# Moving U and its products into the MLP, one reciprocal per elimination step, and input normalization on ScalarE

### What is the reference?

```python
# x: (16, 128, 144), cond: (16, 144); 16 heads of 9; all float32
ada = silu(c) @ W_ada + b_ada
shift_msa, scale_msa, gate_msa, shift_mlp, scale_mlp, gate_mlp = split(ada, 6)
h = layernorm(x) * (1 + scale_msa) + shift_msa
x = x + gate_msa * attention(h, W_qkv, b_qkv, W_proj, b_proj)   # full softmax, 16 heads
h = layernorm(x) * (1 + scale_mlp) + shift_mlp
x = x + gate_mlp * (gelu(h @ W_fc1 + b_fc1) @ W_fc2 + b_fc2)    # 144 -> 576 -> 144

U, _ = qr(P)                       # P: (144, 64)
R = expm(A)                        # A: 16 antisymmetric 64x64 matrices from silu(cond) @ W.T + b
z = x @ U
x = x + (z @ R - z) @ U.T
```

### What does the change do?

U and (R - I) U^T are made during the MLP instead of at b = 16 and 17. The pivot of an elimination step is written into PSUM beside the next pivot, so that one reciprocal serves both. The input is normalized on ScalarE as x * rstd + shift, with shift = -mean * rstd from GpSimd. The third elimination step of b = 0, 1, 10 and 12 to 15 is issued ahead of the generator's products. The products of stages MATRIX, MATRIX + 1 and ODD go to bank 4. The first four second normalizations are spread over b = 12 to 14, and a Gelu of one column stands on ScalarE at b = 17.

```diff
+            def shifts(first, last):
+
+                pool.wait_ge(s_rstd1, first // 2 + 1)
+                mean = mv[:, first:last, 0:1].rearrange("p b a -> p (b a)")
+                link(nc.gpsimd.tensor_tensor(shift[:, first:last], mean, rstd[:, first:last], ALU.mult))
+                nc.gpsimd.tensor_scalar(shift[:, first:last], shift[:, first:last], -1.0, None, ALU.mult).then_inc(s_rstd1, 1)
+
             pool.wait_ge(k_fill, 3)
             inverse_roots(0, 4, s_var1, 1, s_rstd1)
+            shifts(0, 4)
...
-                link(nc.gpsimd.tensor_tensor(root[:, at], rec[:, at], mhalf[:, 0:1], ALU.pow))
+                link(nc.gpsimd.tensor_tensor(root[:, at], rec[:, k, 0:1], mhalf[:, 0:1], ALU.pow))
...
+            def normalized(b):
+
+                wait(act, s_xnT, b)
+                act.wait_ge(s_rstd1, 2 * (b // 4) + 2)
+                nc.scalar.activation(xn[:, :], x_all[:, b, :], ACT.Identity, bias=shift[:, b:b + 1],
+                                     scale=rstd[:, b:b + 1]).then_inc(s_xn, 1)
...
             def products_copied():
 
                 act.wait_ge(s_Mp, 1)
-                for n in range(4):
-                    nc.scalar.activation(M_all[:, 2 * n:2 * n + 2, :].rearrange("p s c -> p (s c)"), bank[n][:, 0:2 * C],
-                                         ACT.Copy).then_inc(s_M, 1)
+                for p in range(2):
+                    nc.scalar.activation(M_all[:, NQ * p:NQ * p + NQ - 1, :].rearrange("p s c -> p (s c)"),
+                                         bank[(7, 4)[p]][:, 0:(NQ - 1) * C], ACT.Copy).then_inc(s_M, 1)
+                act.wait_ge(s_Mp, 2)
...
+                    nc.scalar.activation(M_all[:, NQ * p + NQ - 1, :], bank[3 - p][:, 0:C], ACT.Copy).then_inc(s_M, 1)
...
+                if b == B + 1:
+                    nc.scalar.activation(scrap[:, :], mtwo[:, :], ACT.Gelu_apprx_tanh).then_inc(s_table, 1)
...
-                if only(b, B + 1):
-                    products_copied()
...
+                if normalizing(b):
+                    normalized(b + 2)
...
-                    got_rec = lk.mark(nc.vector.reciprocal(rec[:, kk], bank[7][:, kk]))
                 if B:
+                    wait(dve, s_root, k)
+                    got_sign = lk.mark(TS(cB[:, :], bkk, 0.0, nroot2[:, j], ALU.is_ge, ALU.mult))
                     wait(dve, s_zm, k)
                     got_c = lk.mark(STT(c[:, :], bkk, cG[:, j], zm[:, :], ALU.mult, ALU.subtract))
-                    wait(dve, s_root, k)
-                    got_sign = lk.mark(TS(cB[:, :], bkk, 0.0, nroot2[:, j], ALU.is_ge, ALU.mult))
+                    lk.need(got_sign)
+                    link(STT(bank[7][:, 3 * RD:3 * RD + 1], cB[:, :], root[:, j], bkk, ALU.add, ALU.subtract))
+
+
+
+                first, last = (0 if G else 1), (2 if B else 1)
+                pivots = bank[7][:, k:3 * RD + 1:3 * RD - k][:, first:last]
+                got_rec = lk.mark(nc.vector.reciprocal(rec[:, k, first:last], pivots))
+                lk.need(got_rec)
                 if G:
-                    lk.need(got_rec)
-                    got_cG = lk.mark(TS(cG[:, kk], Z[:, kk], rec[:, kk], negmask[:, kk], ALU.mult, ALU.mult))
+                    got_cG = lk.mark(TS(cG[:, kk], Z[:, kk], rec[:, k, 0:1], negmask[:, kk], ALU.mult, ALU.mult))
                 if B:
-                    lk.need(got_sign)
-                    got_pivot = lk.mark(STT(w[:, :], cB[:, :], root[:, j], bkk, ALU.add, ALU.subtract))
+                    got_cB = lk.mark(STT(cB[:, :], c[:, :], rec[:, k, 1:2], cG[:, j], ALU.mult, ALU.add))
                 if G:
                     lk.need(got_cG)
                     cols = columns_left(k)[0]
                     STT(Z[:, cols], bank[7][:, cols], cG[:, kk], Z[:, cols], ALU.mult, ALU.add).then_inc(s_Gstep, 1)
                 if B:
-                    lk.need(got_pivot)
-                    link(nc.vector.reciprocal(w[:, :], w[:, :]))
-                    link(STT(cB[:, :], c[:, :], w[:, :], cG[:, j], ALU.mult, ALU.add))
+                    lk.need(got_cB)
                     cols = columns_left(k)[1]
                     STT(Z[:, cols], bank[7][:, cols], cB[:, :], Z[:, cols], ALU.mult, ALU.add).then_inc(s_Bstep, 1)
...
-                    if q == 2 and b == HALVES:
-                        halves_joined(0)
...
-                    if q == 1 and b == B + 1:
-                        U_copied()
...
-                        transposed_E()
                         normalized_again(4)
-                        normalized_again(5)
+                        sums_of_diagonals()
...
-                    if q == 2 and normalizing(b):
-                        normalized(b + 2)
                     if q == 3 and closing(b):
                         gated(b - 2)
-                    if q == 3 and b == B - 2:
-                        for j in range(4):
-                            normalized_again(j)
+                    if q == 3 and B - 4 <= b < B - 1:
+                        normalized_again(b - B + 4)
+                    if q == 1 and b == B - 2:
+                        normalized_again(3)
                     if q == 3 and b == B:
-                        scaled_UT()
                         more_squarings_then_R()
+                        normalized_again(5)
...
+                if Q == 1:
+                    transposed_E()
+                if Q == 2:
+                    U_copied()
                 for j in range(4):
                     if Q >= 1:
+                        if Q == 1 and j == 2:
+                            scaled_UT()
...
-                product(5, Bm, oddL).then_inc(s_high, 1)
+                pe.wait_ge(s_QT, b + 2)
+                product(4, Bm, oddL).then_inc(s_high, 1)
...
-                    matrices_T(A0, 5, s_LTp)
+                    pe.wait_ge(s_QT, b + 2)
+                    matrices_T(A0, 4, s_LTp)
...
-                pe.wait_ge(s_UT, 2)
-                pe.wait_ge(s_oT, 2 * B - 2)
                 asked = pe.value_load(flag[0:1, 0:1])
                 with pe.If(asked > 0):
+                    pe.wait_ge(m_h2, 4)
+                    pe.wait_ge(s_oT, 2 * B - 2)
...
+            def U_parts(part):
                 if part == 0:
-                    pe.wait_ge(s_Bstep, RD - 1)
-                    pe.wait_ge(m_h2, 4)
+                    pe.wait_ge(s_Gstep, RD - 1)
+                    pe.wait_ge(m_gT, 6)
...
                 if b == B + 1:
-                    products()
+                    pe.wait_ge(s_ldm, 16 * (7 + 2 * FK))
+                    pe.wait_ge(s_E, 2 * B)
+                    fc1_main(0, 0)
                 if prepares(b):
                     qkv(b + 1)
                 if weighing(b):
                     scores_T(b - 1, 0)
                 step(b, 1, heads_back if closing(b) else None)
                 if b == B + 1:
-                    pe.wait_ge(s_ldm, 16 * (7 + 2 * FK))
-                    fc1_main(0, 0)
+                    fc1_main(0, 1)
...
+                third_first = within(b, 0, ENTRIES - 1) or b == HALVES or squaring(b)
+                if third_first:
+                    step(b, 2)
                 generator_stage(b)
-                if b == B:
-                    U_parts(b, 0)
-                step(b, 2)
+                if not third_first:
+                    step(b, 2)
+                if weighing(b) and third_first:
+                    scores_T(b - 1, 1)
                 if closing(b):
                     bank5_read(b)
                     normalized_T(b - 2)
                 if b == B + 1:
-                    fc1_main(0, 1)
-                if weighing(b):
+                    fc1_main(0, 2)
+                if weighing(b) and not third_first:
                     scores_T(b - 1, 1)
-                if b == B:
-                    U_parts(b, 1)
                 step(b, 3, projection if closing(b) else None)
                 if b == B:
                     more_squarings()
-                    U_parts(b, 2)
...
+            def products(n):
+
+                if n == 0:
+                    pe.wait_ge(s_R, 1)
+                    pe.wait_ge(s_UT, 2)
+                    pe.wait_ge(m_hT, B)
+                    pe.wait_ge(m_gT, 5 * NQ - 4)
+                else:
+                    pe.wait_ge(m_gT, 5 * NQ)
+                for c in (range(NC - 2) if n == 0 else range(NC - 2, NC)):
                     for p in range(2):
                         own, half, Q = slice(64 * p, 64 * p + 64), slice(64 * (c % 2), 64 * (c % 2) + 64), c // 2
-                        ins = mm(bank[2 * p + Q // 2][half, C * (Q % 2):C * (Q % 2) + C], Xm[own, c, :], UT[own, :],
-                                 start=True, stop=True)
+                        dst = bank[(7, 4)[p]][half, C * Q:C * Q + C] if n == 0 else bank[3 - p][half, 0:C]
+                        ins = mm(dst, Xm[own, c, :], UT[own, :], start=True, stop=True)
                 ins.then_inc(s_Mp, 1)
...
+                if Q == 2:
+                    pe.wait_ge(s_UT, 2)
```

(72 more changed lines are left out.)

10 lines of the change are left out of this document (removed).

### Where does the old version spend its time?

How to read it: one execution, slowest core, us unless ns; L and a number is a source line. 1 busy time by engine, 2 the same in 40 slices (tenths; PEclk the granted TensorE clock), 3 DMA queues, 4 the chain that set the end, 5 groups by cost and what they waited for, 6 DMA issues and landing times.

```text
span 312.7 us, 8833 instructions
## 1 busy us (share of the span) xinstructions
PE 276.1 (88%) x3215; PEld 200.8 (64%) x3215; DVE 213.2 (68%) x948; ACT 129.6 (41%) x274; POOL 103.7 (33%) x298
## 2 busy tenths in 40 slices
PE   2897969888999979999999898989787799999995
PEld 1766444665767766676777757777675454765983
DVE  6128485788898888999977836767768445932543
ACT  2123334445545544555446225554434146250321
POOL 7412231432323532355423223323124118840000
PEclk9999899999999999999999859999979689999999
DMA  7928000000000000000000000000000000000013
GB/s 210 249 62 302 4 7 6 11 9 9 3 2 2 2 1 2 2 4 3 2 2 3 0 2 2 3 2 3 2 2 1 2 2 0 3 1 2 0 39 114
DMA packets 9779, 8.44 MB, mean 27 GB/s; under 512 B 2064, under 2 KB 9334, under 8 KB 9608
## 3 DMA queue, kind: packets, MB, share of 16 engines
q1 hardware_dynamic: 9380, 7.11, 8.0%
q10 hardware_dynamic: 356, 0.75, 0.8%
HBM read 6.40 MB, written 1.20 MB: 24 GB/s over the span
## 4 chain that ended last, share of the span: by engine, by line
PE 71%; DVE 20%; issue 5%; ACT 2%; ACTq 1%; DVEq 0%
PE banks L1469 6%; PE banks L1630 5%; PE banks L1359 5%; PE banks L1395 5%; PE banks L1614 5%; PE banks L1364 5%; PE banks L1209 4%; PE banks L1360 4%; PE banks L1423 4%; PE banks L1407 4%; PE banks L1473 4%; DVE qstk L984 3%; PE banks L1433 2%; DVE cB L929 2%; PE banks L1444 2%
## 5 line engine op out<-in xcount | busy, mean ns | idle before, releaser
L406 POOL TENSOR_TENSOR root<-rec,mhalf 128x1 f32<-128x1 f32 x63 | 34.4, 545 | 143.0 <-DVE Z L925 142.9
L984 DVE TENSOR_REDUCE qstk<-banks 128x8 f32<-128x1024 f32 x32 | 38.9, 1217 | 3.5 <-PE banks L1395 3.4
L910 DVE RECIPROCAL rec<-banks 128x1 f32<-128x1 f32 x63 | 10.3, 164 | 40.0 <-PE banks L1473 36.6
L545 ACT ACTIVATE E<-banks 128x1024 f32<-128x1024 f32 x32 | 32.8, 1024 | 8.0 <-PE banks L1407 7.8
L1469 PE MATMUL banks<-Z,ident 128*128 128x65 f32 x126 | 26.1, 290 | 10.2 <-DVE Z L931 9.7
L1469 PEld LDWEIGHTS banks<-Z,ident 128*128 128x128 f32 x126 | 19.8, 196 | 19.5 <-issue 12.1
L1407 PEld LDWEIGHTS banks<-QM,KT 32*128 32x128 f32 x512 | 17.4, 187 | 15.4 <-issue 15.4
L1395 PE MATMUL banks<-KT,QT 32*128 32x128 f32 x512 | 24.1, 304 | 1.7 <-DVE wskT L711 1.6
L1407 PE MATMUL banks<-QM,KT 32*128 32x128 f32 x512 | 23.4, 297 | 2.2 <-issue 2.2
L1473 PE MATMUL banks<-Z,ident 128*128 128x64 f32 (+62 forms) x126 | 23.4, 265 | 0.4 <-DVE Z L931 0.4
L1395 PEld LDWEIGHTS banks<-KT,QT 32*128 32x128 f32 x512 | 17.9, 192 | 7.9 <-issue 7.9
(11 more groups left out here) (255 smaller groups left out, 625.7 us busy)
## 6 DMA issues: line engine op xcount, KB each, us to landing
gates<-gates_dram SPq DMA_DIRECT2D x1, 2304.0 KB, 8.6
x_all<-in_x_dram SPq DMA_DIRECT2D x4, 288.0 KB, 6.0
out_dram<-x_all SPq DMA_DIRECT2D x8, 144.0 KB, 2.0
wskew<-in_L_cond_W_dram SPq DMA_DIRECT2D x4, 283.5 KB
A<-v SPq DMA_DIRECT2D x63, 4.0 KB
wada<-in_L_cond_W_ada_dram ACTq DMA_DIRECT2D x1, 432.0 KB
wfc1a<-in_L_cond_W_fc_dram SPq DMA_DIRECT2D x1, 288.0 KB
wfc2a<-in_L_cond_W_fc_dram SPq DMA_DIRECT2D x1, 288.0 KB
```

Source lines behind the costliest of these rows:

```text
L406: link(nc.gpsimd.tensor_tensor(root[:, at], rec[:, at], mhalf[:, 0:1], ALU.pow))
L545: nc.scalar.activation(E[:, g, :, :, :].rearrange("p r j t -> p r (j t)"), scored(g), ACT.Exp).then_inc(s_E, 1)
L984: nc.vector.tensor_reduce(qstk[b % 2][:, 8 * g:8 * g + 8, D:D + 1].rearrange("p (j r) a -> p r (j a)", r=4), scored(g).rearrange("p r (j m ...
```

### How fast was the old version?

| | |
|---|---|
| median time | 312.27 us |
| time of the profiled execution | 314.51 us |
| its span, first to last instruction | 312.7 us |
| TensorE matmuls (PE) busy | 276.1 us |
| VectorE (DVE) busy | 213.2 us |
| ScalarE (ACT) busy | 129.6 us |
| GpSimd (POOL) busy | 103.7 us |
| mean granted TensorE clock | 0.962 |
| 236 to 254 us: PE busy, clock | 14.21 of 18 us, 0.81 |
| 270 to 285 us: PE busy, clock | 15.00 of 15 us, 1.00 |
| chain that ended last | PE 71%, DVE 20%, issue 5%, ACT 2% |

### Faster or slower?

Faster: a run takes 4.5% less time than it did.

| | before | after |
|---|---|---|
| median, in the same comparison | 312.8 us (10 runs) | 300.87 us (10 runs, 298.52 to 304.78) |
| ratio | | 0.9551, 95% interval 0.950 to 0.9601 |
| profiled execution | 314.51 us, span 312.7 | 298.51 us, span 296.7 |
| mean TensorE clock of it | 0.962 | 0.992 |
| PE / DVE / ACT / POOL busy | 276.1 / 213.2 / 129.6 / 103.7 us | 267.5 / 205.6 / 135.8 / 106.3 us |

The forecast time was 302 us. The ratio and its interval come from the executions within 1.5% of the fastest of their kernel (298.8 us after, 312.8 us before), while the medians in the table are of all ten, and these stand as 0.962 to 1.

The account below looks back on a forecast made before the run. TensorE was taken to bound the kernel, held back by VectorE at elimination steps. Gains of 5.5, 2.5, 5.5, 0.5, 1.5 and 0.5 less 2.7, 0.7, 0.5 and 2.0 made 10.1 us: 302 us, between 297 and 307.5.

Parts of the forecast that it names:

- TensorE bounds it, and VectorE holds it back at the elimination steps: Whole kernel: TensorE busy 276.1 of 312.7 us; VectorE, 213.2 us busy, delays it where elimination steps separate TensorE work.
- The third step ahead of the generator's products: Batches 0, 1, 10, 12 to 15: VectorE's chain runs under matmuls; half of 9.7 us plus queue wait, 5.5 us gained.
- The second normalizations spread, with the clock behind them: Four normalizations in a row from 222.52 spread over three batches; the slower clock behind them should shrink: 2.5 us gained.
- U and its products out of batches 16 and 17: Around batches 16 and 17: 2.1 us wait, 2.97 us of products and copies leave the path; about 5.5 us gained.
- -2.7 and -0.7 in the MLP: MLP: U's products and transposes add about 2.7 us at full clock; VectorE's scaling of U may stall one fc1 0.7 us.
- the stall of 0.7 us: MLP: VectorE's scaling of U may stall one fc1 by 0.7 us.
- One reciprocal, and the normalization on ScalarE: Elimination steps and input: VectorE is relieved, but the chain of one step hardly shortens; 1.5 us gained.
- The strongest way to the other side: Some 60 elimination steps: pivot through PSUM lengthens each by 0.25 us, 15 us more, 317 us; slower given 0.04.
- The start: Kernel start: ScalarE's start, behind two more GpSimd operations, costs perhaps 0.5 us.
- Hidden waits that surface: No place named: waits hidden before come to light and cost 2 us more.
- The table load and bank 4: Gelu table load of 1.28 us issued early, mostly hidden, 0.5 us gained; bank 4 for three single products, 0.5 us.

### Why the time came out as forecast, and where the steps were off

The kernel took 300.9 us where 302 was forecast, and 312.8 us before the change. Two causes of about equal size carry the gain. At full clock it gained 7.0 us, most of it by issuing the third elimination step of some batches ahead of the generator's products, which alone gave 5.8 us. And the time that TensorE spends at half clock fell from 24.3 to 9.7 us on average, worth 6.6 us. Both sizes come from a fit of span = (a number for each kernel) + 0.45 x (time at half clock) over 51 executions of eight kernels: before, changed, and six with a part of the change alone or taken back. The gain at full clock is 302.2 less 295.2 us. The forecast added up 10.1 us, nearly all as waits that go, with the clock as a part of one term. So the total was close, but its split was not: terms for waits that were too large made up for a clock that was mostly left out, so part of the agreement is luck.

- **What bounds the kernel.** "TensorE bounds it, and VectorE holds it back at the elimination steps" held. TensorE's matmul instructions are the same 3,215; its waits for a step's last update fell from 9.7 to 6.5 us, and the chain that ended last is 69% TensorE (71% before).
- **The third step ahead of the generator's products, forecast as 5.5 us.** This is the main cause of the gain at full clock. Put alone into the kernel before, it gave 5.8 us there, and the waits for a step's last update fell from 9.7 to 5.6 us; taken out of the changed kernel it cost 5.5 us, of which about 1.5 us came from an order on VectorE that no longer fitted. Batch 0 gave 1.6 to 1.7 us and batch 1 gave 1.0 to 1.1, and the squaring batch that ran at full clock in both kernels 0.6 us (13.4 to 12.8 us).
- **The second normalizations spread, with the clock behind them, forecast as 2.5 us.** (The prediction calls them input normalizations.) The mechanism was right and its two parts were mis-sized. With the four put back in a row the span at full clock was the same (295.1 against 295.2 us, uncertainty 0.6), but the time at half clock was 18.9 instead of 9.7 us, 4.1 us of cost. TensorE was busy 3.66 of the 5.2 us there, and the clock stood at 0.50 for the next 10.2 us. The Trainium skill, TensorE: Matmul & The Clock Gate, section on the HAM clock gate, says that "the default state is throttled, and activity releases the throttle". The trace agrees in kind: in all four profiles with the normalizations in a row a half-clock stretch came behind the idle time. It doesn't come behind each such stretch: with TensorE busy for 2.25 of 3.6 us the clock stayed up in the changed kernel, and with 2.26 of 3.6 us in the same work it fell for 3.4 us where the input was normalized on VectorE.
- **U and its products out of batches 16 and 17, forecast as +5.5 us, with -2.7 and -0.7 in the MLP.** The lead of the changed kernel did grow from 12.6 to 18.6 us over batch 17, and the MLP took 43.7 us instead of 41.0, so the 2.7 us were right and the stall of 0.7 us is not to be seen (one fc1 waits for 0.6 us, as one did before). But the 6 us were not all waits: before, 6.8 us of that stretch ran at half clock, and that is some 3 us of them. Alone, this part gave 1.1 us at full clock and 2.9 us by the clock (17.8 us at half clock instead of 24.3). This is the step of the prediction that failed: it took 5.5 us for waits off the path from rows that were measured at half clock, as the 2.97 us of the products were, which take 1.45 us at full clock in the MLP.
- **The half clock at batches 11 and 12, for which the forecast had nothing.** In the profile of before these held 10.2 us at half clock, worth 4.6 us, and in the profile of after none. What ended it isn't settled. The profiles with the third step first alone and with it last again have none there either, and the ones with the old step and with U in the MLP alone have 6.8 and 3.4 us.
- **One reciprocal, and the normalization on ScalarE, forecast as 1.5 us together.** Taken back one at a time, they cost 1.4 and 2.0 us at full clock (each with an uncertainty of 0.6 us). For the reciprocal that is not shown: two of the four executions with the old step were no slower at full clock than the changed kernel. And the third step first and U in the MLP, each alone, already sum to 6.9 of the 7.0 us, so the four numbers aren't shares of one sum. What the two are worth together stays open between 0 and 3.4 us. The chain of a step is 1.47 instead of 1.52 us long, and the new step gives some back: at five steps GpSimd's root takes 1.05 to 1.08 instead of 0.55 us, because it now starts together with a wide operation of VectorE, and two of the batches there took 24.8 us instead of the 23.6 us with the old step.
- **The strongest way to the other side**, the pivot through PSUM lengthening each step by 0.25 us, fell: the chain got 0.05 us shorter, and with the old step put back the kernel was no faster.
- **The start, forecast to lose 0.5 us.** It gained: the first qkv product started at 15.9 instead of 16.2 us, and at 16.2 us again with the input normalized on VectorE. Up to the third qkv product that kernel lost 1.7 us at full clock, most of the 2.0 us that it lost in all.
- **Hidden waits that surface, forecast as 2 us,** were not measured as a whole. One is in the trace: TensorE waits 1.0 us for VectorE's normalized attention output at batch 16, where before the longest such wait was 0.2 us.
- **The table load and bank 4**, 0.5 us each in the forecast, were not tried alone. The load stands on ScalarE at 232.23 us now, before the last products of attention are done. The Trainium skill, ScalarE: Activation LUTs, section What ACT_TABLE_LOAD costs, gives about 1283 ns for the load; the trace has 1.28 us before and after.

### What carries over to other kernels?

Look at the granted clock of the stretch before taking a duration from it as a price: work moved out of a half-clock stretch gives less than its rows say, and ending the idle time ahead of that stretch may give more. When a short chain on another engine separates two pieces of TensorE work, issue the chain's trigger ahead of any independent block of matmuls; here that one reordering gave 5.8 us of 302 at full clock. And judge parts by span and clock together, over several executions: parts of 1 to 3 us vanish in a spread of 6 us that the clock makes.

### What did the runs show of the hardware?

One us at half clock cost 0.45 us of span, close to the 0.5 us that a TensorE without any idle time would lose. The same kernel met between 4 and 18 us of half clock from one execution to the next. At least one stretch of 3.4 us near 30 us was in seven of the eight profiles; others came at different places, and with the same idle time ahead of it (1.3 of 3.6 us) one came in one kernel and not in another. Why they come in one execution and not in another isn't settled.

A root on one column on GpSimd (0.54 us) took 1.05 to 1.08 us in the five places where an operation of VectorE on 128 x 512 elements of SBUF started with it, and a product on one column 0.55 instead of 0.19 us. That the two engines share something there is the likely reading; only the durations were measured.
